# Second scores with keys on partitions in place of transposed weights, and normalisations on ScalarE

**Profiler page.** One profiled execution on the slowest core, in us unless ns is written; L12 is line 12 of the kernel. 1 busy time (PEld: TensorE's weight loads), 2 busy tenths in 40 slices (PEclk: granted clock), 3 DMA queues, 4 the chain that ended last, 5 costly groups with the idle time before them and its releaser, 6 DMA issues.

```text
span 2211.5 us, 62676 instructions
## 1 busy us (share of the span) xinstructions
PE 2062.9 (93%) x16710; PEld 1652.3 (75%) x16710; DVE 2002.2 (91%) x8424; ACT 1691.8 (77%) x6113; POOL 1359.1 (61%) x1849
## 2 busy tenths in 40 slices
PE   4899999999999999999999999999999999839997
PEld 3687777777777777777777877777777777627775
DVE  3699999999999999999999999999999999945664
ACT  1688888888888888888888888888888888816775
POOL 4556666666666666666666666666666665426776
PEclk9999999999999999999999999999999999969999
DMA  8555544444544444444545444455554443424674
GB/s 211 78 83 88 85 81 81 78 79 81 88 88 85 80 81 78 79 81 88 88 88 83 77 80 79 79 88 88 88 79 82 75 71 65 69 56 138 206 212 143
DMA packets 195740, 206.02 MB, mean 93 GB/s; under 512 B 36663, under 2 KB 183102, under 8 KB 195393
## 3 DMA queue, kind: packets, MB, share of 16 engines
q1 hardware_dynamic: 175426, 151.11, 39.5%
q0 software_dynamic: 19968, 50.90, 9.0%
HBM read 45.53 MB, written 59.90 MB: 48 GB/s over the span
## 4 chain that ended last, share of the span: by engine, by line
PE 60%; DVE 19%; issue 11%; ACT 4%; POOL 3%; DMA 2%; SPq 0%; DVEq 0%; POOLq 0%; ACTq 0%
PE ps_t L1217 12%; PE ps_b L1126 12%; PE ps_y L1233 9%; PE ps_a L1133 8%; DVE sc L876 4%; ACT pr L684 3%; PE ps_b L1160 3%; PE ps_s L1210 3%; PE ps_c L1120 3%; POOL out_dram L606 3%; DVE onehot L954 3%; PE ps_a L1175 2%; DVE h L804 2%; DVE xhat L822 2%; PE ps_s L1209 2%
## 5 line engine op out<-in xcount | busy, mean ns | idle before, releaser
L684 ACT ACTIVATE pr<-sc,nmax 128x128 f32<-128x128 f32 (+1 forms) x2048 | 908.3, 447 | 125.5 <-DVE nmax L876 117.0
L876 DVE CUSTOM_DVE_ANT_0 sc<-ps_s,alibi 128x128 f32<-128x128 f32 (+1 forms) x2048 | 642.0, 349 | 13.3 <-PE ps_s L1210 5.6
L1217 PE MATMUL ps_t<-ident,pr 128*128 128x128 f32 x3072 | 523.7, 279 | 7.1 <-ACT pr L684 3.9
L1217 PEld LDWEIGHTS ps_t<-ident,pr 128*128 128x128 f32 x3072 | 357.5, 143 | 75.4 <-issue 25.6
L684 ACT ACTIVATION_READ_ACCUMULATOR pr<-sc,nmax 128x1 f32 x2048 | 392.2, 192 | 0.0
L694 ACT ACTIVATE w_room<-ps_t 128x384 f32<-128x384 f32 x512 | 247.5, 483 | 97.4 <-PE ps_t L1217 97.4
L887 DVE COPY w_room<-ps_t 128x384 f32<-128x384 f32 x512 | 282.7, 552 | 9.0 <-PE ps_t L1217 4.3
L1210 PE MATMUL ps_s<-kst,qst 96*128 96x256 bf16 x1024 | 277.5, 271 | 0.0
L1209 PE MATMUL ps_s<-kst,qst 96*128 96x128 bf16 x1024 | 227.0, 222 | 8.2 <-DMA kst<-part 5.7
L523 POOL TENSOR_TENSOR xb<-x,tok_bias 128x512 f32<-128x512 f32 x64 | 81.5, 1273 | 236.6 <-DVE h L804 236.5
L1233 PE MATMUL ps_y<-w_room,vpad 128*32 128x256 f32 (+1 forms) x4096 | 220.2, 333 | 0.7 <-ACT w_room L694 0.7
(11 more groups left out here) (186 smaller groups left out, 5032.0 us busy)
## 6 DMA issues: line engine op xcount, KB each, us to landing
qst<-part SPq DMA_DIRECT2D x384, 128.0 KB
kst<-part SPq DMA_DIRECT2D x384, 128.0 KB
alibi<-rows_dram SPq DMA_DIRECT2D x160, 132.0 KB, 2.6
rows_dram<-blank SPq DMA_DIRECT2D x60, 264.0 KB
rows_dram<-blank SPq DMA_DIRECT2D x1, 5280.0 KB
x<-in_tok_emb_dram,ids POOLq DMA_INDIRECT x128, 5.6
rows_dram<-h,place_i POOLq DMA_INDIRECT x128, 2.5
w_room<-in_w_dram SPq DMA_DIRECT2D x1, 2048.0 KB
```

The lines of the kernel that those rows point to most:

```text
L684: last = s_.activation(pr[h % 2][:, c0:c1], sc[h % 2][:, c0:c1], ACT.Exp, bias=nmax[:, h % 2, t:t + 1], scale=-1.0, accum_out=sums[s.par][ ...
L876: last = v.tensor_tensor_reduce(out=sc[h % 2][:, c0:c1], in0=ps_s[h % 2][:, c0:c1], in1=alibi[:, head_of(h), c0:c1], scale=-(DH ** -0.5), ...
L1217: last = m.transpose(ps_t[h % 2][:, i * P:(i + 1) * P], pr[h % 2][:, i * P:(i + 1) * P], ident[:])
```

**Starting point.**

| | before |
|---|---|
| median of three runs | 2214.63 us |
| profiled execution: own time | 2213.21 us |
| profiled execution: span | 2211.5 us |
| TensorE busy in the span | 2062.9 us (93%) |
| VectorE busy | 2002.2 us (91%) |
| ScalarE busy | 1691.8 us (77%) |
| GpSimd busy | 1359.1 us (61%) |
| mean granted TensorE clock | 0.985 |
| chain that ended last | PE 60%, DVE 19%, issue 11%, ACT 4%, POOL 3% |

**Computes.**

```python
x = tok_emb[ids] + pos_emb
q, k, v = x @ wq.T + bq, x @ wk.T + bk, x @ wv.T + bv               # one head of 128
head = softmax(q @ k.T / sqrt(128)) @ v
h = layernorm(concat([head, head]) @ wo.T + bo + x) * gamma + beta
y = layernorm(h)                                                     # 16 heads of 16
s = (y @ Wq.T + bq).heads @ (y @ Wk.T + bk).heads.T / sqrt(16) + slope[head] * (key - query)
w = softmax(where(key <= query, s, -inf))
h = h + (w @ (y @ Wv.T + bv).heads) @ Wo.T + bo
f = layernorm(h); e = argmax(f @ router_w.T + router_b)
out = h + relu(relu(f @ w1[e] + b1[e]) @ w2[e] + b2[e])
```

**Change tried.** The first scores are kept for the row maximum alone. The maxima are split into two bf16 parts, turned by 32x32-block transposes on VectorE, and sent by DMA to two partitions of the stacked queries. The stacks grow from 96 to 128 partitions: three more hold the ALiBi slope against the key's position, two the maxima, the rest a step function that pushes keys of the other tile out. A second product, keys as the stationary operand and queries moving, gives scores with keys on partitions; ScalarE exponentiates them from PSUM into the buffer that the values are multiplied with, and GpSimd sets what lies above the diagonal to zero. Columns of ones beside the values give the sums of the weights. VectorE transposes the result, divides, and transposes back. The three normalisations and several copies move from VectorE to ScalarE, one cast from GpSimd to ScalarE. Three buffers instead of two hold stacks, values and residual. All places are new.

```diff
-            def weights(s, h):                      # ScalarE
-                    last = s_.activation(pr[h % 2][:, c0:c1], sc[h % 2][:, c0:c1], ACT.Exp, bias=nmax[:, h % 2, t:t + 1],
-                                         scale=-1.0, accum_out=sums[s.par][:, t, head_of(h):head_of(h) + 1])
-            def evacuate(s, h):
-                s_.activation(prT[h % (2 * QUADS)], ps_t[1][:, 0:3 * P], ACT.Copy).then_inc(prT_odd, 1)
+                act.wait_ge(again_done, NH * s.n + h + 1)
...
+                s_.activation(pT[:, at:at + 3, :].rearrange("p b q -> p (b q)"), ps_t[h % 2][:, 0:3 * P], ACT.Exp,
+                              scale=DH ** -0.5).then_inc(pT_ready, 1)
+            def norm1(s):                           # norm2, norm3 alike
+                for t in range(TT):
+                    last = s_.activation(xhat[:, t, :], h0[:, t, 0:D], ACT.Identity, bias=shift[0][:, t:t + 1], scale=scale[:, t:t + 1])
...
-            def evacuate(s, h):                     # VectorE
-                v.tensor_copy(prT[h % (2 * QUADS)], ps_t[0][:, 0:3 * P]).then_inc(prT_even, 1)
+            def tops_of(s, g):
+                v.tensor_copy(tops[g][:, 0, :, :], top).then_inc(tops_ready, 1)
+                v.tensor_tensor(tops[g][:, 1, :, :], top, tops[g][:, 0, :, :], ALU.subtract).then_inc(tops_ready, 1)
+                v.transpose(topsT[g][:], tops[g][:].rearrange("p a h t -> p (a h t)")).then_inc(topsT_ready, 1)
+            def turn_mix(s, r):
+                v.transpose(yq[:, r % 2, :, :].rearrange("p j r -> p (j r)"), ps_y[:, 0:T]).then_inc(yq_ready, 1)
+            def recip(s, gr):
+                v.reciprocal(rsums[:], yq[:, :, :, DH]).then_inc(rsums_ready, 1)
+            def scale_mix(s, gr):
+                v.tensor_tensor(yn[:].rearrange("p j o d -> p o j d"), yq[:, :, :, 0:DH], rsums[:, :, :, None].to_broadcast([P, 2, T // 32, DH]),
+                                ALU.mult).then_inc(yn_ready, 1)
+            def turn_back(s, gr):
+                v.transpose(ynT[:, gr, :], yn[:].rearrange("p j o d -> p (j o d)")).then_inc(ynT_ready, 1)
...
+            def mask(s, j):                         # GpSimd
+                pool.wait_ge(pT_ready, NH * s.n + 2 * j + 2)
+                g.affine_select(out=diagonals, in_=diagonals, compare_op=ALU.is_ge, fill=0.0, base=0,
+                                pattern=[[0, 4], [1, P]], channel_multiplier=-1).then_inc(masked, 1)
...
+            def top_rows(s, g):                     # SyncE
+                wait_alone(sp, passed, topsT_ready, 2 * s.n + g + 1)
+                for j in range(QUADS):
+                    sp.dma_start(rows_of[:, :, j, :], topsT[g][32 * j:32 * (j + 1), :]).then_inc(tops_in[g], 16)
...
-            def turn(s, h):                         # TensorE
-                for i in range(3):
-                    last = m.transpose(ps_t[h % 2][:, i * P:(i + 1) * P], pr[h % 2][:, i * P:(i + 1) * P], ident[:])
+            def again(s, h):
+                if h % (NH // 2) == 0:
+                    pe.wait_ge(tops_in[h // (NH // 2)], 64 * (s.n + 1))
+                if later(s) or h >= 2:
+                    pe.wait_ge(pT_ready, NH * s.n + h - 1)
+                m.matmul(dst[:, 0:T], k[:, hd, 0:P], q[:, hd, :], start=True, stop=True)
+                m.matmul(dst[:, T:3 * P], k[:, hd, P:T], q[:, hd, P:T], start=True, stop=True).then_inc(again_done, 1)
...
             def mix(s, r):
+                pe.wait_ge(masked, NH // 2 * s.n + 2 * (r + 1))
+                if later(s) or r:
+                    pe.wait_ge(yq_ready, ROUNDS * s.n + r)
...
-            def recip_turn(s):
-                turn_tokens(ps_c, rexp).then_inc(rT_done, 1)
```

More of the change, by code:

```diff
@@ L1 @@
 from contextlib import ExitStack
+import numpy as np
 import concourse.bass as bass
@@ L25 @@
 PARTS = 6
+BUFFERS = 3
 QPART = (0, 1, 2, 0, 1, 0)
 KPART = (0, 0, 0, 1, 1, 2)
+SLOPE_ROW, TOP_ROW, STEP_ROW, STEP = PARTS * DH, PARTS * DH + 3, PARTS * DH + 5, 9
 MASKED = -1e30
@@ L63 @@
[L63 to L107, removed]
+    "ids": dict(SP=-67.58),
@@ new lines @@
+    "gather": dict(Pool=-52.42),
+    "embed": dict(Pool=-38.46),
+    "embed_turn": dict(ACT=-36.51, PE=-36.41),
+    "tok_qk": dict(ACT=-35.25, PE=-35.99),
+    "tok_v": dict(PE=-32.64, ACT=-32.87),
+    "tok_scores": dict(PE=-34.33),
+    "tok_softmax": dict(DVE=-35.56, ACT=-33.09),
+    "tok_turn": dict(ACT=-32.11, PE=-31.91, DVE=-30.7),
+    "tok_mix": dict(PE=-31.18, ACT=-30.18),
+    "tok_out": dict(PE=-28.8, DVE=-29.64),
+    "stats1": dict(DVE=-28.77),
+    "aggregate1": dict(DVE=-28.04),
@@ new lines @@
+    "rstd1": dict(Pool=-20.12),
+    "shift1": dict(DVE=-23.9),
+    "norm1": dict(ACT=-20.08),
+    "affine": dict(Pool=-16.8),
+    "residual": dict(Pool=-5.82),
+    "stats2": dict(DVE=-18.55),
+    "aggregate2": dict(DVE=-18.42),
+    "rstd2": dict(Pool=-11.32),
+    "shift2": dict(DVE=-16.87),
+    "norm2": dict(ACT=-13.8),
+    "norm_turn": dict(PE=-11.2, ACT=-10.71),
+    "project_q": dict(ACT=-8.92, PE=-8.73, DVE=-9.11),
+    "project_k": dict(PE=-5.92, ACT=-7.02, DVE=-7.94),
+    "project_v": dict(ACT=-5.47, PE=-5.09),
@@ new lines @@
+    "split_q": dict(ACT=-5.69, Pool=-4.02),
+    "split_k": dict(ACT=-4.14, Pool=-1.4),
+    "stack": dict(SP=-11.64),
+    "scores": dict(PE=0.27),
+    "peak": dict(DVE=-1.53),
+    "tops": dict(DVE=6.04, SP=2.93),
+    "again": dict(PE=11.52),
+    "weights": dict(ACT=11.97),
+    "mask": dict(Pool=17.75),
+    "mix": dict(PE=19.69),
+    "turn_mix": dict(DVE=18.4),
+    "recip": dict(DVE=22.47),
+    "scale_mix": dict(DVE=22.83),
+    "turn_back": dict(DVE=25.64),
+    "out2": dict(PE=38.21),
@@ new lines @@
+    "hidden_rows": dict(DVE=38.34),
+    "stats3": dict(DVE=40.21),
+    "aggregate3": dict(DVE=40.38),
+    "rstd3": dict(Pool=45.27),
+    "shift3": dict(DVE=42.73),
+    "norm3": dict(ACT=44.82),
+    "router_turn": dict(ACT=47.74, PE=45.95),
+    "logits": dict(PE=48.09),
+    "add_bias": dict(DVE=46.66),
+    "find_top": dict(DVE=47.63),
+    "match_top": dict(DVE=49.16),
+    "number_matches": dict(DVE=52.33),
+    "find_first": dict(DVE=52.92),
+    "choose": dict(DVE=53.75),
+    "name_expert": dict(Pool=60.37),
@@ new lines @@
+    "rank": dict(PE=57.14),
+    "take_rank": dict(DVE=54.5),
+    "over": dict(DVE=56.32),
+    "fresh": dict(DVE=57.12),
+    "fresh_two": dict(DVE=57.58),
+    "beyond": dict(DVE=58.72),
+    "diagonal": dict(DVE=57.92),
+    "spread": dict(DVE=58.45),
+    "before": dict(PE=61.2),
+    "gap": dict(DVE=58.84),
+    "jump": dict(DVE=59.52),
+    "carry": dict(DVE=61.49),
+    "position": dict(DVE=60.36),
+    "next_row": dict(DVE=67.49),
+    "next_limit": dict(Pool=68.52),
+    "pick_rank": dict(DVE=61.48),
@@ L108 @@
+    "sum_rank": dict(DVE=62.17),
+    "place": dict(DVE=64.35, Pool=70.2),
 }
 QUADS = 4
-BY_HEAD = ("scores", "weights", "turn", "evacuate")
-BY_ROUND = ("mix",)
+PIECES = dict(scores=16, peak=16, tops=2, again=16, weights=16, mask=8, mix=4, turn_mix=4, recip=2, scale_mix=2, turn_back=2)
 ROUNDS = NH // QUADS
 AHEAD = -int(min(min(places.values()) for places in PLACES.values()) // NH)
-BEHIND = 1 + int(max(max(places.values()) for name, places in PLACES.items() if name not in BY_HEAD + BY_ROUND) // NH)
+BEHIND = 1 + max(int((max(places.values()) + NH * (1 - 1 / PIECES.get(name, 1))) // NH) for name, places in PLACES.items())
@@ L151, in plan @@
         if engine in places:
-            for head in range(NH) if name in BY_HEAD else range(ROUNDS) if name in BY_ROUND else (None,):
-                at = places[engine] + (head or 0) * (QUADS if name in BY_ROUND else 1)
-                steps.append((at % NH, name, -int(at // NH), () if head is None else (head,)))
+            for piece in range(PIECES.get(name, 1)):
+                at = places[engine] + piece * (NH // PIECES.get(name, 1))
+                steps.append((at % NH, name, -int(at // NH), (piece,) if name in PIECES else ()))
     return [step[1:] for step in sorted(steps, key=lambda step: (step[0], step[1]))]
@@ L163, in run_iterations, with bf16_part @@
     for it in range(-AHEAD, NS + BEHIND):
-        for name, ahead, head in steps:
+        for name, ahead, piece in steps:
             s = seq_at(it + ahead)
             if s is not None:
-                ops[name](s, *head)
+                ops[name](s, *piece)
+def bf16_part(x):
+    return float((np.array([x], np.float32).view(np.uint32) & np.uint32(0xffff0000)).view(np.float32)[0])
 def build(nc, a):
+    slope, SLOPE_VALUES = np.float32(4 * 2.0 ** -0.5), []
+    for _ in range(3):
+        SLOPE_VALUES.append(bf16_part(slope))
+        slope = np.float32(slope - np.float32(SLOPE_VALUES[-1]))
     slopes = [float((2.0 ** -0.5) * (2.0 ** -0.5) ** i) for i in range(NH)]
@@ L226, in build @@
         rstd = [sb(f"rstd{i}", [P, TT]) for i in range(2)]
+        shift = [sb(f"shift{i}", [P, TT]) for i in range(3)]
         xhat = sb("xhat", [P, TT, D])
@@ L229, in build @@
         h1 = sb("h1", [P, TT, D])
```

(123 more changed lines are left out.)

284 lines of the change are left out of this document (133 added, 151 removed).

**Forecast.** VectorE at 25 us and TensorE near 25 were to bound the loop over 64 sequences, period about 26.4 us: 2215 - 205 (64 x 3.2) + 15 (longer pipeline, set-up) = 2025 us, between 1945 and 2140 with 8 chances in 10.

**After the run.** Slower: a run takes 9.6% more time than it did.

The changed kernel is slower: 1.0958 times the time before, with a 95% interval of 1.0931 to 1.0984.

The account below looks back on a forecast made before the run.

Parts of the forecast that it names:

- What the change frees on VectorE: Sequence loop, VectorE: loses about 9.7 us of work, gains some 5.5, leaving about 25 of 29.2 us a sequence.
- the one on GpSimd: Sequence loop, GpSimd: eight 128x512 masks of about 0.6 us, 4.8 on top of 18.9; about 22, not the limit.
- the packing: Sequence loop: VectorE at 25 and TensorE near 25 us give a period of about 26.4, since neither packs perfectly.
- TensorE's saving: Sequence loop, TensorE: forming scores again instead of three transposes saves about 0.16 us a head, 2.6 us a sequence.
- The rival named for the slower side: Peaks, transpose, maxima DMA, second scores: two open 2.6 us TensorE waits a sequence return 333 us, about 2358; slower 0.11.
- the two ends of the loop: Outside the loop's steady period: a longer pipeline and set-up give back some 15 us.

Follow-up runs that it names:

- the eight iotas: Kernel before the change with eight unread iotas of 128x512 a sequence added on GpSimd, writing to spare SBUF: 2303.3 us, ratio 1.0403.

**Why the prediction was wrong.**

The forecast was 2025 us, faster by 9%; the kernel became 9.6% slower. The main cause is GpSimd's wide work on SBUF, which holds up VectorE: with GpSimd's 128x512 operations cut to a few columns in both kernels, the changed one takes 2207 us and the one before 2182 us, so 187 of the 211 us that separate them go with that work. Its new part, the masks, is worth 91 us: cut to 128x8 elements they left 2334 us. The same number of selects added to the kernel before, on data that nobody uses, made that one 157 us slower. That GpSimd's operations make VectorE's longer is shown row by row. VectorE's busy time alone did not make the kernel slower, though (28.5 us a sequence, 29.0 before): the longer period is idle time, and that this grows out of the same work is shown by those two kernels as a whole, not wait by wait.

- What the change frees on VectorE was sized nearly right. The forecast was 4.2 us a sequence (29.2 to 25); with GpSimd's work cut away VectorE's busy time is 22.8 us against 26.1, 3.3 us less. The new transposes took 437 ns, forecast as 415.
- The step that failed is the one on GpSimd: eight masks of about 0.6 us on an engine that was busy for 573 of 900 us, "still not the limit". Their length was right (641 ns) and so was GpSimd's load (21.7 us a sequence, forecast 22). But they were priced by GpSimd's own idle time. They were paid for on VectorE, whose small operations wait until GpSimd's operation ends: a product of two numbers per partition took 764 ns, and 161 ns with GpSimd's work cut away. VectorE's losses of this kind grew from 3.3 to 6.2 us a sequence, about 1.3 us of it beside masks and the rest beside GpSimd operations that both kernels have and that now meet other VectorE operations; VectorE was busy for 28.5 us, not 25. The profile before had the sign in the rows read for the forecast: a normalisation there took 773 ns in the mean, although its smallest cases took 0.4 us. A plainer one was not read: of two operations over 128x64 with both inputs in SBUF, one took five times as long as the other.

```profile
L1035 DVE TENSOR_TENSOR beyond<-ranks,position 128x64 f32<-128x64 f32 x20 | 23.9, 1193 | 0.7
...
L1022 DVE TENSOR_TENSOR position<-beyond,gap 128x64 f32<-128x64 f32 x20 | 4.9, 246 | 0.0
```

- The second step that failed is the packing. The forecast gave the period 1.4 us above VectorE's work, without a reason from a row (26.4 against 25); it came out at 32.4 us, with VectorE idle for 3.9 us of it. The engines have small gaps and wait for each other in a fixed order with two score banks: in 600 us TensorE waited 36 us for a small VectorE step of the routing and 28 us for the residual sum. That these waits grow out of the same delays is argued, not shown one by one.
- TensorE's saving was there: with GpSimd's work cut away it is busy for 25.9 us a sequence, against 28.7 in the kernel before with the same cut. In the changed kernel as it is, the granted clock was at the 1.2 GHz level in stretches, 0.92 in the mean of the loop: it fell at 1066.8 us, after 1.5 us of waiting for VectorE, and the key projection then took 3.22 us, against 1.73 in the kernel before. What this adds to the period was not isolated. A mean of 0.92 can hold at most some 2.6 us of the 32.4 (an estimate: products at half the clock taking twice as long, all of them on the path). The lower clock alone is not the cause: extra products that brought it to 0.99, with small masks, gave 2353 us, not less than the 2334 us without them (they cost time of their own), and the added selects slowed a kernel whose clock stayed at 1.00.
- The rival named for the slower side, the round trip of the row maxima, did not occur in the changed kernel: in 600 us TensorE waited 2.4 us for them, where 5.2 us a sequence had been feared. That the kernel did become slower is no merit of that warning.
- The gain would not have come in full without GpSimd either. With its work cut away the period was 28.6 us, not 26.4, and the chain of waits ran through SyncE: the first maxima, sixteen DMA issues in one order, the landing of the next stacks. Issuing the maxima from ScalarE made it worse (2544 us), so this second limit is read from the chain and not shown by a run.
- At the two ends of the loop 30 us were lost, 15 forecast: GpSimd's two selects and an iota over 4096 columns in the set-up (11.3 us together) now stand ahead of the first gather, the first scores come 14 us later, and the loop's end is 16 us longer.

**What to carry to other kernels.**

Work added to GpSimd also moves its other operations, and these then meet other VectorE operations: the eight iotas held up hardly anything themselves and still cost 91 us. A small operation whose mean is several times its smallest case is the sign to look for, and a timeline of both engines shows the partner. When steps share one in-order queue, write down which later step each of them now stands in front of: an order that is harmless at one period can be the limit at the next.

**What the runs showed of the hardware.**

- A VectorE product over 128x2 took 764 ns in the mean in the changed kernel and 161 ns with GpSimd's 128x512 work cut to a few columns; an addition over 128x32 took 1187 and 186 ns.
- An operation with one input in PSUM and one in SBUF was not touched: the ALiBi addition over 128x256 took 417 ns before, 415 ns with eight selects added, 414 ns in the changed kernel.
- A VectorE subtraction over 128x32 with both inputs in SBUF took 533 ns in the mean where it began inside a GpSimd select of 128x512, and 192 ns where it began inside an iota of that size, which writes without reading.
- A normalisation over 128x256 from SBUF to SBUF took 1.36 us where it began inside a GpSimd addition of 128x512 (1.31 us) and ended just behind it; the shortest cases took 0.4 us.
- One small DMA issue took 0.5 to 0.65 us on SyncE and as much on ScalarE, in order with that engine's other work.
